# Last sign counts one step earlier in the wide places, and the bias product as two row tiles

### What does this kernel compute?

```python
x = x + 0.5 * ffn(layernorm(x))
x = x + attn(layernorm(x))
x = x + 0.5 * ffn(layernorm(x))

def ffn(flat):                                  # 64 experts, the best 8 count
    scores = softmax(flat @ router.T + router_bias)
    topk_w, topk_idx = top_k(scores, 8)
    w_dense = scatter(topk_w, topk_idx)         # [rows, 64]
    return flat * topk_w.sum(-1) + w_dense @ expert_bias

def attn(x):                                    # 32 heads of 32, 8 key/value heads
    draft = rope(q) @ rope(k).T + causal
    keep = top_k(draft, max(128, S - int(0.9 * S)))
    scores = draft / sqrt(32), where not keep: -inf
    return softmax(scores) @ v @ Wo.T
```

### Which lines change?

In places wider than 8 blocks whose second predecessor has at least 8 blocks (`ahead`), the counts k = 2 of place j + 1 are issued in step j, mixed with its exponentials, instead of at the start of step j + 1. For the same places TensorE issues the verdict product (flags) after 0.87 of the step's units instead of at its end, VectorE runs normalise() ahead of the last nearest(), and reads the flag one mask later. In A and C the mix is written twice side by side, so that its transpose fills 128 partitions; the biases lie with one half of the columns on each half of the partitions, and each of the two products uses its own 64 rows. A few hand-set times of A are moved.

```diff
--- before.py
+++ after.py
@@ -110,7 +110,8 @@
     link(nc.vector.reciprocal(b.small[:, t % U, 3:4], b.small[:, t % U, 1:2]))
     link(nc.vector.tensor_scalar(b.small[:, t % U, 4:5], b.small[:, t % U, 3:4], 0.5, None, ALU.mult))
     link(nc.vector.tensor_tensor(b.rest[:, t % U, :], b.e64[:, t % U, :], b.rest[:, t % U, :], ALU.subtract))
-    nc.vector.tensor_scalar(b.mix[:, t % U, :], b.rest[:, t % U, :], b.small[:, t % U, 4:5], None, ALU.mult).then_inc(sm["mix"], 1)
+    nc.vector.tensor_scalar(b.mix[:, t % U, :, :], b.rest[:, t % U, :].rearrange("p (o e) -> p o e", o=1).broadcast_to([P, 2, E]),
+                            b.small[:, t % U, 4:5], None, ALU.mult).then_inc(sm["mix"], 1)
     link(nc.vector.tensor_tensor(b.small[:, t % U, 5:6], b.small[:, t % U, 2:3], b.small[:, t % U, 4:5], ALU.mult))
     link(nc.vector.scalar_tensor_tensor(b.x[:, t % U, :], b.xn[:, t % U, :], b.small[:, t % U, 5:6], b.x[:, t % U, :], ALU.mult, ALU.add))
     yield at + 22
@@ -135,11 +136,13 @@
     nc.tensor.matmul(logits, b.ones[0:1, :], b.rbias[0:1, :], start=False, stop=True).then_inc(sm["logits"], 1)
     yield at + 17
     pe.wait_ge(sm["mix"], t + 1)
-    nc.tensor.transpose(b.psum[0:E, b.ffn_bank(t) + 1, 0:P], b.mix[:, t % U, :], b.eye[:, :]).then_inc(sm["mixT"], 1)
+    nc.tensor.transpose(b.psum[:, b.ffn_bank(t) + 1, 0:P], b.mix[:, t % U, :, :].rearrange("p o e -> p (o e)"),
+                        b.eye[:, :]).then_inc(sm["mixT"], 1)
     yield at + 18
     pe.wait_ge(sm["mixTcopy"], t + 1)
     for j in range(2):
-        last = nc.tensor.matmul(b.psum[:, b.ffn_bank(t) + j, :], b.mixT[:, t % U, :], b.ebias[:, j * BANK:(j + 1) * BANK],
+        half = slice(j * E, (j + 1) * E)
+        last = nc.tensor.matmul(b.psum[:, b.ffn_bank(t) + j, :], b.mixT[half, t % U, :], b.ebias[half, :],
                                 start=True, stop=True)
     last.then_inc(sm["mixed"], 1)
 
@@ -163,7 +166,7 @@
                          accum_out=b.small[:, t % U, 1:2]).then_inc(sm["expd"], 1)
     yield at + 17.5
     act.wait_ge(sm["mixT"], t + 1)
-    nc.scalar.activation(b.mixT[:, t % U, :], b.psum[0:E, b.ffn_bank(t) + 1, 0:P], ACT.Copy).then_inc(sm["mixTcopy"], 1)
+    nc.scalar.activation(b.mixT[:, t % U, :], b.psum[:, b.ffn_bank(t) + 1, 0:P], ACT.Copy).then_inc(sm["mixTcopy"], 1)
 
 
 def copy_xT(nc, t, b, bank, done):
@@ -242,16 +245,17 @@
     b.top = sb("top", [P, U, TOP])
     b.e64 = sb("e64", [P, U, E])
     b.rest = sb("rest", [P, U, E])
-    b.mix = sb("mix", [P, U, E])
-    b.mixT = sb("mixT", [E, U, P])
+    b.mix = sb("mix", [P, U, 2, E])
+    b.mixT = sb("mixT", [2 * E, U, P])
     b.router = sb("router", [P, DC, E])
     b.rbias = sb("rbias", [1, E])
-    b.ebias = sb("ebias", [E, D])
+    b.ebias = sb("ebias", [2 * E, BANK])
 
 
 def load_router(sp, b, dram, loaded):
     sp.dma_start(b.router[:, :, :], dram["router"].rearrange("(c p) e -> p c e", p=P)).then_inc(loaded, 16)
-    sp.dma_start(b.ebias[:, :], dram["ebias"]).then_inc(loaded, 16)
+    for j in range(2):
+        sp.dma_start(b.ebias[j * E:(j + 1) * E, :], dram["ebias"][:, j * BANK:(j + 1) * BANK]).then_inc(loaded, 16)
     sp.dma_start(b.rbias[:, :], dram["rbias"]).then_inc(loaded, 16)
 
 
@@ -291,7 +295,7 @@
                 sp.dma_start(future[:, :], dram["future"]).then_inc(su["w"], 16)
                 sp.dma_start(b.steps[:, :], dram["steps"]).then_inc(su["w"], 16)
                 sp.dma_start(b.tab[:, :, :], dram["tab"].rearrange("(t p) c -> p t c", p=P)).then_inc(su["w"], 16)
-                sp.wait_ge(su["w"], 7 * 16)
+                sp.wait_ge(su["w"], 8 * 16)
 
             @block.vector
             def _(dve):
@@ -304,7 +308,7 @@
                 nc.vector.memset(moments[:, :, :, :], 0.0)
                 nc.vector.memset(moments16[:, :, :, :, :], 0.0)
                 nc.vector.memset(k1[:, :, :, :], 1.0).then_inc(su["fill"], 1)
-                dve.wait_ge(su["w"], 7 * 16)
+                dve.wait_ge(su["w"], 8 * 16)
 
                 nc.vector.tensor_copy(b.eye16[:, :], b.eye[:, :])
                 nc.vector.tensor_scalar(b.eye16_minus[:, :], b.eye[:, :], -1.0, None, ALU.mult)
@@ -358,7 +362,7 @@
                         if t:
                             pe.wait_ge(sm["hTcopy"], 2 * t)
                         yield from ffn_tensor(nc, pe, t, sm, b, 1)
-                        yield 36
+                        yield 34.5
                         transpose8(nc, pe, t, sm["h"], t + 1, b, b.ffn_bank(t), sm["hT"])
                         for c in range(DC):
                             yield 40 + c * A_PERIOD / DC
@@ -408,7 +412,7 @@
                     def tile(t):
                         yield 9
                         yield from ffn_scalar(nc, act, t, sm, b, 1)
-                        yield 38
+                        yield 37
                         act.wait_ge(sm["hT"], t + 1)
                         act.wait_ge(sm["logits"], t + 1)
                         copy_xT(nc, t, b, b.ffn_bank(t), sm["hTcopy"])
@@ -476,7 +480,7 @@
                             if j:
                                 link(last)
                         nc.vector.bn_aggr(b.mv[:, t % U, :], b.stats[:, t % U, :]).then_inc(sm["var2"], 1)
-                        yield 28
+                        yield 28.5
                         dve.wait_ge(sm["rstd2"], t + 1)
                         dve.wait_ge(sm["xT"], t + 1)
                         nc.vector.tensor_scalar(b.xn[:, t % U, :], b.x[:, t % U, :], b.mv[:, t % U, 0:1], b.rstd[:, t % U, 0:1],
@@ -528,6 +532,7 @@
                                                            ALU.mult)
                         copied.then_inc(sm["sums"], 1)
                         link(last)
+                        yield 105
                         link(nc.vector.tensor_reduce(sums[:, t % U, 0, :], prod[:, 0, :, :], AX.X, ALU.add))
                         dve.wait_ge(sm["sums"], t + 1)
                         e2, s1 = sums[:, t % U, 0, :], sums[:, t % U, 1, :]
@@ -606,7 +611,7 @@
                         if t >= 2:
                             pe.wait_ge(sm["x1"], t - 1)
                         if t == 0:
-                            pe.wait_ge(sm["router"], 3 * 16)
+                            pe.wait_ge(sm["router"], 4 * 16)
                         yield from ffn_tensor(nc, pe, t, sm, b, 33)
                     staggered(tile, C_PERIOD)
 
@@ -664,6 +669,7 @@
 NARROW = TILES // 2
 R_AT = (0.06, 0.25, 0.42)
 FLAG_AT, NEXT_R_AT = 1.0, 0.75
+TAIL, EARLY_FLAG_AT = 0.92, 0.87
 
 
 def phase_b(nc, b, dram):
@@ -701,12 +707,42 @@
             unit_no[u] = len(unit_no)
 
 
+    def ahead(p):
+        return searching(p) and blocks[p] > NARROW and here(p - 2) and blocks[p - 2] >= NARROW
+
+    def early_out(j):
+        return here(j - 2) and ahead(j + 1)
+
+    def counts(p, k):
+        return [("S", p, k, h) for h in range(REP)] if searching(p) else []
+
+    def scalar_steps(j):
+        first = [] if ahead(j) else counts(j, 2)
+        rest = []
+        if searching(j + 1) and blocks[j + 1] <= NARROW:
+            first += counts(j + 1, 1)
+        else:
+            rest += counts(j + 1, 1)
+        rest += counts(j + 2, 0)
+        if ahead(j + 1):
+            rest += counts(j + 1, 2)
+        todo = [(kind, p, kb, 0) for kind, p, kb in units[j]]
+        if here(j - 2):
+            todo.insert(min(LAG, blocks[j - 1]) if here(j - 1) else 0, ("O", j - 2, 0, 0))
+        span = TAIL if ahead(j + 1) else 1.0
+        steps, done = list(first), 0
+        for n, unit in enumerate(todo):
+            while done < len(rest) and (done + 0.5) / len(rest) * span <= n / len(todo):
+                steps.append(rest[done])
+                done += 1
+            steps.append(unit)
+        return steps + rest[done:]
+
     sign_no = {}
-    for j in range(-2, N):
-        for p, k in ((j, 2), (j + 1, 1), (j + 2, 0)):
-            if searching(p):
-                for h in range(REP):
-                    sign_no[p, k, h] = len(sign_no)
+    for j in range(-2, N + 2):
+        for kind, p, k, h in scalar_steps(j):
+            if kind == "S":
+                sign_no[p, k, h] = len(sign_no)
 
     def last_unit(p):
         return unit_no["T", p, blocks[p] - 1]
@@ -929,7 +965,7 @@
                     if here(j + 2):
                         events += [(f, ("R", j + 2, h + 1)) for h, f in enumerate(R_AT)]
                     if searching(j):
-                        events.append((FLAG_AT, ("F", j, 0)))
+                        events.append((EARLY_FLAG_AT if ahead(j + 1) else FLAG_AT, ("F", j, 0)))
                     if here(j + 3):
                         events.append((NEXT_R_AT, ("R", j + 3, 0)))
                     at = spread(events, len(todo))
@@ -1008,29 +1044,15 @@
 
                 act.wait_ge(sm["fill"], 1)
                 for j in range(-2, N + 2):
-                    counts = [(p, k, h) for p, k in ((j, 2), (j + 1, 1), (j + 2, 0)) if searching(p) for h in range(REP)]
```

(29 more changed lines are left out.)

### Where does the old version spend its time?

One profiled execution on the slowest core, in us unless ns is written; L12 is line 12 of the kernel. 1 busy time (PEld: TensorE's weight loads), 2 busy tenths in 40 slices (PEclk: granted clock), 3 DMA queues, 4 the chain that ended last, 5 costly groups with the idle time before them and its releaser, 6 DMA issues. The chain is left out here.

```text
span 4165.5 us, 54025 instructions
## 1 busy us (share of the span) xinstructions
PE 3328.5 (80%) x15624; PEld 1554.3 (37%) x15864; DVE 3184.1 (76%) x6410; ACT 2684.5 (64%) x4577; POOL 1282.4 (31%) x3980
## 2 busy tenths in 40 slices
PE   6999947887688777886876688888777888887997
PEld 3444423333233333332333233333333333333444
DVE  4666759888888798887887888888688898883333
ACT  1222228888588688886886788888688888882111
POOL 1222224322133543222344332333443223341000
PEclk9999968999899889998997899999879999998998
DMA  3111220000010110000001000010110000002221
GB/s 115 65 64 64 79 58 17 11 9 9 7 21 15 25 27 12 9 8 15 16 20 35 12 10 10 10 21 12 24 30 13 10 7 10 13 16 95 76 76 46
DMA packets 221736, 123.85 MB, mean 30 GB/s; under 512 B 188164, under 2 KB 206852, under 8 KB 221316
## 3 DMA queue, kind: packets, MB, share of 16 engines
q1 hardware_dynamic: 221316, 119.36, 10.2%
HBM read 76.28 MB, written 42.99 MB: 29 GB/s over the span
## 5 line engine op out<-in xcount | busy, mean ns | idle before, releaser
L903 PE MATMUL banks<-pT,v_sb 128*65 128x512 f32 x2176 | 1177.8, 625 | 26.5 <-ACT oT L1007 25.1
L992 ACT ACTIVATE pT<-banks 128x512 f32<-128x512 f32 x1088 | 635.6, 592 | 503.1 <-PE banks L875 495.8
L850 PE MATMUL banks<-k_sb,q_sb 128*128 128x512 bf16 (+3 forms) x1188 | 470.1, 396 | 336.6 <-DVE sc L1136 298.8
L1136 DVE TENSOR_SCALAR_CACHE_REDUCE sc<-banks 128x1024 f32<-128x1024 f32 (+7 forms) x768 | 673.9, 903 | 41.5 <-PE banks L855 30.0
L1163 DVE MAX8 near<-keys 128x8 f32<-128x256 f32 (+14 forms) x480 | 653.5, 1361 | 16.5
L983 ACT ACTIVATE junk<-sc,t_all 128x256 fp8e4<-128x256 f32 (+14 forms) x480 | 599.4, 1249 | 34.2 <-DVE sc L1136 32.4
L983 ACT ACTIVATE junk<-sc,tt 128x256 fp8e4<-128x256 f32 (+14 forms) x480 | 597.0, 1246 | 4.1 <-POOL tt L1047 4.1
L983 ACT ACTIVATE junk<-sc,tiny 128x256 fp8e4<-128x256 f32 (+14 forms) x480 | 595.3, 1246 | 0.9 <-DVE sc L1148 0.8
L852 PE MATMUL banks<-k_sb,q_sb 96*128 96x512 bf16 (+3 forms) x1280 | 497.1, 399 | 89.6 <-DVE sc L1136 84.4
L869 PE MATMUL banks<-q_sb,k_sb 128*128 128x512 bf16 x940 | 380.8, 405 | 175.3 <-DVE mk L1277 85.4
L875 PEld LDWEIGHTS banks<-eye,mk 128*128 128x128 bf16 x4352 | 356.2, 102 | 294.9 <-issue 61.6
(11 more groups left out here) (230 smaller groups left out, 4342.7 us busy)
## 6 DMA issues: line engine op xcount, KB each, us to landing
q_sb<-scratch_qk SPq DMA_DIRECT2D x896, 32.0 KB, 1.9
scratch_qk<-parts SPq DMA_DIRECT2D x16, 960.0 KB, 3.7
a_x<-in_x SPq DMA_DIRECT2D x16, 512.0 KB, 4.3
scratch_x<-a_x SPq DMA_DIRECT2D x16, 512.0 KB, 3.0
scratch_attn<-o_sb SPq DMA_DIRECT2D x128, 64.0 KB, 1.6
c_xn<-scratch_attn SPq DMA_DIRECT2D x16, 512.0 KB, 3.6
c_x<-scratch_x SPq DMA_DIRECT2D x16, 512.0 KB, 4.5
out<-c_x SPq DMA_DIRECT2D x16, 512.0 KB, 2.6
```

Of the source, the lines that this page charges most:

```text
L850: nc.tensor.matmul(r_slot(n)[:, j:j + wj], q_sb[:, p % QS, 0, h, :], k_sb[:, group[p] % 2, 0, col:col + wj], start=True, stop=False)
L903: nc.tensor.matmul(psum[0:VP, 6, :], v_sb[:, group[p] % 2, kb, :], pT[:, n % PTS, :], start=(kb == 0), stop=(kb == blocks[p] - 1)).then_in ...
L992: nc.scalar.activation(pT[:, tn % PTS, :], psum[:, 4 + n % 2, :], ACT.Exp, scale=SCALE)\
L1136: v.tensor_scalar(sc[:, p % SCS, h, c * CHUNK:c * CHUNK + w], r_slot(n)[:, 0:w], 0.0, None, ALU.add, ALU.max, accum_out=mx[:, p % 4, c, h: ...
```

### How long did it take before?

| | |
|---|---|
| median of 3 runs | 4169.12 us (4164.02 to 4169.69) |
| the profiled execution | 4167.25 us, its span 4165.5 us |
| TensorE matmul busy | 3328.5 us (80%) |
| VectorE busy | 3184.1 us (76%) |
| ScalarE busy | 2684.5 us (64%) |
| GpSimd busy | 1282.4 us (31%) |

### What was predicted before the run?

VectorE was taken to set the pace in the middle stage's wide places, and TensorE to be the chain in the last stage. 4169 - 86 (middle) - 12 (outer stages) = 4071 us, between 4015 and 4150.

### Faster or slower?

The kernel now needs 4.8% less time.

The changed kernel takes 3966.6 us (median of 4 runs, 3956.24 to 3970.99) against 4166.69 us before: the ratio is 0.952, with a 95% interval of 0.950 to 0.954. That is 200 us less, where 98 us less were forecast.

What follows compares the result with a forecast made beforehand.

Steps and rivals of the forecast that it cites:

- The place and the kind of the gain: Middle stage, wide places: VectorE's waits in directions() and read_flag() lie on the path, 53.7 us per growing and shrinking stretch, 215 us in all.
- The share recovered: Middle stage: of the 215 us of VectorE's waits, 40% was expected to come off, 86 us.
- the cut: Middle stage: only 40% of 215 us, since ScalarE and TensorE leave little room below 240 us and early counts delay exponentials.
- The way to the other side: Wide places: early counts block ScalarE on differences, each of 60 places ends 0.5 us later, 4200 us; chance of slower 0.11.
- last stage: Bias product on TensorE, 1.98 us for each of 16 tiles: overlapping two row tiles saves a quarter to a half, 8 to 16 us.
- first stage: TensorE has idle time there, so little was added for it: 12 us in all, together with the last stage.

### Why the prediction had the direction right and the size wrong

**The cause of the outcome.** In the wide places VectorE waited at two points for the end of the step's other queues: in directions() for the last sign counts, which ScalarE began only behind all exponentials (57 of the 60 places), and in read_flag() for the verdict product, which TensorE issued behind all its units (32 places, 28 of them while the places shrink). Over the 60 wide places that was 161 + 65 = 226 us. The change lifts both things out of the end of the queues, and 27 us of these waits are left; the 60 places went from 2052 to 1881 us. Neither half does this alone. With the counts moved and the verdict product left at the end, the kernel took 4223 us, 57 us more than before, since VectorE then waited 213 us for the product and 103 us for new scores (14 us before). With the verdict side moved and the counts left, it took 4154 us, 12 us less, since VectorE then waited 213 us for the counts. With the whole change except that the product went back to the end of TensorE's step, it took 4120 us instead of 3967 us, with 155 us at the flag and 82 us for scores.

**Why they need each other.** In the timelines ScalarE and TensorE keep to the order in which their work was issued. A count put ahead of the last exponentials makes those later; the last weight units of TensorE wait for them; and the product, if it stands behind these units, is late by as much. In the changed kernel TensorE's timeline of a place shows it in front of the unit that waits (L905); the last row is VectorE's:

```profile
2329.42 0.17 PE L957 MATMUL banks<-bad,ones 128*128 128x4 bf16 x1
2330.06 0.39 PE L905 MATMUL banks<-q_sb,k_sb 128*128 128x512 bf16 x1 [0.47 <-ACT q_sb L1035]
...
2329.86 0.15 DVE L1203 TENSOR_SCALAR_CACHE_REDUCE heads_bad<-banks 128x4 f32<-128x4 f32 x1
```

VectorE read the flag at 2329.86 us, straight after its second mask and without a wait. With the counts moved alone, the corresponding unit and the values behind it stood ahead of the product, and VectorE waited 3.23 us at the same point. The Trainium skill, PSUM — Partial Sum Buffer, Engine vs sequencer instructions, says that matmuls start and complete in program order and that ScalarE's queue is strictly first in, first out; the timelines agree: with the counts moved alone, the product started 0.87 us after the product with v ahead of it, at 2467.92 us, though VectorE had written its operand by 2459.94 us and had ended normalise(), for which the product waits too, at 2464.06 us.

The waits for new scores are a third point of the same kind. TensorE's first scores of a step wait until VectorE has evacuated the ones before. At one place of the kernel before, TensorE stood idle there for 4.26 us, but VectorE itself then waited 3.32 us in directions(), and this covered the scores:

```profile
2447.21 0.23 DVE L1152 TENSOR_SCALAR dirn<-sgn,tab 128x4 int32<-128x4 f32 x1 [3.32 <-ACT junk L983]
```

With the counts moved alone TensorE's gap at the same place was about as long, 4.04 us, directions() did not wait, and VectorE waited 1.42 us for scores later in that place. This is read from the timelines; no run took this wait away by itself.

**The place and the kind of the gain: right.** The forecast named the two waits of VectorE in the wide places as the path, and put them at about 215 us; summed place by place they were 226 us.

**The share recovered: the step that failed.** The forecast took 40% of the 215 us, 86 us. Measured are 170 us in the 60 wide places, or 75% of the 226 us; 88% of the two waits went (226 to 27 us), while VectorE's waits for new scores grew from 14 to 49 us and its waits for GpSimd's threshold, 11 us, went. Two reasons had been given for the cut. One was that ScalarE and TensorE, busy 197 and 203 us of a stretch of 240 us, would leave it little room. That stretch took 215.8 us after the change, with ScalarE busy 193.5 and TensorE 192.6 us: the room was there, down to VectorE's own 201.8 us, and TensorE's busy time was no floor, since it shrank by 10 us when the granted clock rose from 0.92 to 1.00. The other was that an early count would hold up the exponentials behind it until its difference is there. ScalarE did wait for differences, but only 35 us over the 60 places of the changed kernel. An early count delays what is behind it by its own time too (1.58 us each in one place); with the product ahead of the last units, what VectorE shows is 35 us more of waiting for scores. The forecast counted the delay as a loss although it had the move of the product in the same change.

**The way to the other side: the time came near for half of the change, by another path.** The forecast had 4200 us if the early counts blocked ScalarE on the differences and units and scores came late. With the counts moved alone the kernel took 4223 us, and units and scores did come late. But ScalarE waited only 15 us for differences in the 60 places, less than in the faster changed kernel (35 us). The timeline of a place shows another path: two counts of 1.58 us ahead of the last units, the product behind these units, and the scores behind both. So that the number is near is in part luck.

**The outer stages: last stage right, first stage too small.** The forecast had 8 to 16 us for the last stage; a tile lost 0.84 us, the product's own 0.85 us, which is 13 us over 16 tiles. It took little for the first stage, as TensorE has idle time there; that stage ended 14 us earlier, and 11 us earlier in the kernel with the outer stages alone. That kernel took 4136.6 us, 24 to 38 us less than before, against the 12 us forecast. How much of the first stage's part is the product and how much the moved times was not tried.

### What carries over to other kernels?

Where an in-order engine waits at two points of a step for the ends of two other queues that feed each other, count both waits as one: taking either away moves it to the other point (here 213 us each time), and the gain comes only with the last of them. Look for a third wait that the first two have covered: here it was that for new scores, 14 us before and 103 us with one half of the change. So when a change moves several things at once, ask of each what stands behind it in its own queue, and whether another part of the same change has already taken that off the path. A cut of the forecast because "the other engines are nearly full" should be read against the bottleneck engine's own busy time: here a stretch of 240 us came down to 215.8 us, with 201.8 us of VectorE's work in it.

### What did the runs show that was not expected?

TensorE's clock followed the waits. In the kernel before, TensorE sat idle for 4.26 us ahead of the next scores (2443.07 us in its timeline), and the products of 512 columns behind it took 0.61 to 0.63 us; in the changed kernel the idle time at the corresponding point was 1.20 us (2332.95 us), and they took 0.38 to 0.39 us:

```profile
2443.07 0.61 PE L850 MATMUL banks<-k_sb,q_sb 128*128 128x512 bf16 x1 [4.26 <-DVE sc L1136]
...
2332.95 0.39 PE L886 MATMUL banks<-k_sb,q_sb 128*128 128x512 bf16 x1 [1.20 <-DVE sc L1158]
```

The granted clock was 0.50 from 2443.10 to 2446.90 us of the kernel before, and 1.00 behind the shorter gap. The granted clock of the whole kernel went from 0.907 to 0.942. It goes with the gain but does not explain it: with filler products put into the same gap of the kernel before, the clock reached 0.935, the waits for the sign counts stayed at 160 us, and the time fell by only 17 us. What the clock adds inside the changed kernel was not tried.
